# Bounds of Wo's magnitudes read during the V projection, a fresh split of weight chunks over the down tiles, g_rows at its own place, and GpSimd's rotations ahead of its first mask

**Profiler page.** One profiled execution on the slowest core, in us unless ns is written; L12 is line 12 of the kernel. 1 busy time (PEld: TensorE's weight loads), 2 busy tenths in 40 slices (PEclk: granted clock), 3 DMA queues, 4 the chain that ended last, 5 costly groups with the idle time before them and its releaser, 6 DMA issues.

```text
span 1022.1 us, 16047 instructions
## 1 busy us (share of the span) xinstructions
PE 995.4 (97%) x5048; PEld 514.9 (50%) x5048; DVE 719.8 (70%) x1613; ACT 644.7 (63%) x1548; POOL 422.5 (41%) x399
## 2 busy tenths in 40 slices
PE   7999899979999999999999999999999999999998
PEld 5444444435555554555555555455555545544444
DVE  6878674167787888787788787778868878954111
ACT  6675395557685885777677578577767856524310
POOL 1433120246554554455455355445545544324320
PEclk9999999989999999999999999999999999999999
DMA  9378795324252434354235244434422533330001
GB/s 365 159 286 326 284 350 186 99 89 123 78 175 73 130 117 142 93 157 131 76 109 155 88 131 128 144 94 144 135 82 94 155 109 114 105 133 1 0 21 62
DMA packets 87405, 139.06 MB, mean 136 GB/s; under 512 B 7680, under 2 KB 65792, under 8 KB 80160
## 3 DMA queue, kind: packets, MB, share of 16 engines
q1 hardware_dynamic: 87328, 138.12, 41.1%
HBM read 110.56 MB, written 27.53 MB: 135 GB/s over the span
## 4 chain that ended last, share of the span: by engine, by line
PE 90%; DMA 4%; DVE 2%; ACT 2%; issue 1%; SPq 1%; POOL 0%; POOLq 0%; ACTq 0%
PE bank_u L1626 31%; PE bank_t L1626 19%; PE bank_g L1682 8%; PE bank_u L536 7%; PE bank_d L1626 6%; PE bank_g L536 6%; PE bank_d L756 5%; PE bank_g L1100 4%; PE bank_d L536 2%; DMA stage<-in_w_q 1%; DMA raw<-in_w_gate 1%; PE bank_t L170 1%; DMA raw_k<-in_w_k 1%; DMA g_rows<-g_rows_dram 1%; PE bank_u L1119 0%
## 5 line engine op out<-in xcount | busy, mean ns | idle before, releaser
L1461 POOL TENSOR_TENSOR rot_sin<-rot_sin,rotary_and_mask 128x512 f32<-128x512 f32 x80 | 107.1, 1339 | 126.4 <-ACT rot_sin L1493 126.4
L1570 DVE SCALAR_TENSOR_TENSOR prob<-bank_d,stats,prob 128x128 f32<-128x128 f32 x384 | 106.9, 344 | 35.5 <-PE bank_d L1626 35.4
L1626 PE MATMUL bank_t<-ax_hi,wq_hi 128*128 128x512 f16 x256 | 97.8, 382 | 5.7 <-DVE rot_cos L1554 5.7
L1626 PE MATMUL bank_u<-wo_hi,z_t_hi 128*128 128x512 f16 x256 | 97.8, 382 | 5.7 <-DVE z L1578 4.1
L1682 PEld LDWEIGHTS bank_g<-v,prob 128*128 128x128 f32 x768 | 95.7, 192 | 9.1
L1476 POOL TENSOR_TENSOR sum_eps<-sumsq,eps 128x4 f32<-128x4 f32 x64 | 22.1, 346 | 187.3 <-ACT squares L1530 187.3
L1601 DVE SCALAR_TENSOR_TENSOR z_t_lo<-z,z_gain,z_t_hi 128x128 f16<-128x128 f32 x256 | 96.7, 439 | 2.8 <-ACT z_t_hi L1537 2.8
L1626 PE MATMUL bank_t<-ax_lo,wq_hi 128*128 128x512 f16 x256 | 97.8, 382 | 0.0
L1626 PE MATMUL bank_t<-ax_hi,wq_lo 128*128 128x512 f16 x256 | 97.8, 382 | 0.0
L1626 PE MATMUL bank_u<-wo_hi,z_t_lo 128*128 128x512 f16 x256 | 97.7, 382 | 0.0
L1626 PE MATMUL bank_u<-wo_lo,z_t_hi 128*128 128x512 f16 x256 | 97.6, 381 | 0.0
(11 more groups left out here) (204 smaller groups left out, 2334.4 us busy)
## 6 DMA issues: line engine op xcount, KB each, us to landing
g_rows<-g_rows_dram SPq DMA_DIRECT2D x32, 512.0 KB, 5.5
z_by_blocks<-z_blocks SPq DMA_DIRECT2D x64, 256.0 KB, 2.2
z<-z_by_blocks SPq DMA_DIRECT2D x256, 64.0 KB, 2.0
stage<-in_w_g SPq DMA_DIRECT2D x8, 1024.0 KB, 7.3
stage<-in_w_q SPq DMA_DIRECT2D x8, 1024.0 KB, 6.7
stage<-in_w_o SPq DMA_DIRECT2D x8, 1024.0 KB, 6.1
raw_qo<-in_w_q SPq DMA_DIRECT2D x8, 1024.0 KB, 4.8
raw_g<-in_w_g SPq DMA_DIRECT2D x8, 1024.0 KB, 5.5
```

The costliest lines, as they stand in the source:

```text
L1461: pool.tensor_tensor(rot_b[:, n % 2, :], rot_b[:, n % 2, :], sin, ALU.mult).then_inc(sin_done.sem, 1)
L1570: last = dve.scalar_tensor_tensor(out=p, in0=s_bank[n % 2][:, h * P:(h + 1) * P], scalar=dt(g, 2 * b + kc, h), in1=p, op0=ALU.mult, op1=AL ...
L1626: last = pe.matmul(out, a(k)[i], b(k)[j], start=k == k_range[0] and n == 0, stop=k == k_range[-1] and n == 2)
```

**Old kernel.**

| | us |
|---|---|
| median of three runs | 1026.81 (1025.47 to 1028.62) |
| the profiled execution | 1023.93 |
| its span | 1022.1 |
| TensorE busy | 995.4 |
| VectorE busy | 719.8 |
| ScalarE busy | 644.7 |
| GpSimd busy | 422.5 |

**Computes.**

```python
scale = jnp.mean(jnp.abs(w)); q = jnp.round(jnp.clip(w / (scale + EPS), -1.0, 1.0))   # ternary weights
out = _bitlinear(_bitlinear(h, w_gate) * _bitlinear(h, w_up), w_down)                 # feed-forward, twice
...
q = rope(h @ Wq.T); k = rope(h @ Wk.T); v = h @ Wv.T            # attention, h = layernorm(x)
dt = softplus(h @ Win.T + dt_bias); g = dt * -exp(A_log_bias); G = cumsum(g)   # per chunk of 128
y = (q k^T * exp(G_i - G_j), causal) (v * dt)  +  q exp(G) state
y = y / rms(y) * gnorm_w * silu(h @ Wg.T)
x = x + y @ Wo.T
```

**Modification.** Four things are changed.

The bound of Wo is split off as a batch of its own, `LATE`. Wo's eight chunks are summed in V, one each behind copies 2, 4, 5, 6, 7, 9, 10 and 11. SP issues the first three reads behind `first_loads` and the other five behind the stores of V's steps 4 to 8. A third `turn` follows V's step 13, a third `spread` its step 14, and `late` multiplies `inv_o`. ScalarE waits for it ahead of the first split of Wo.

`BY_STEP` hands the rest out anew. The up steps keep their chunks; the eight down tiles get 0, 2, 0, 0, 1, 1, 0, 1 sums and 1, 0, 1, 0, 1, 0, 1, 0 maxima.

ScalarE's splits of Wq and Wg move from behind copies 10 and 12 to behind copies 12 and 14.

`g_rows` gets room outside `GATE`, the wait for V's stores moves ahead of the first read of v, and GpSimd's prologue begins R0 R1 M0 where it began M0 R0 R1.

```diff
-BACK = "k", "q", "o", "g", "n"
+BACK = "k", "q", "g", "n"
+LATE = ("o",)
+BATCHES = FRONT, BACK, LATE
...
-BY_STEP = [(1, 1)] * 4 + [(1, 0)] + [(2, 1)] * 2 + [(1, 1), (0, 1)] + [(2, 0)] * 4
+BEFORE_V = 2 + 2 * KVH
+BY_STEP = [(1, 1)] * 4 + [(1, 0), (0, 1), (2, 0), (0, 1), (0, 0), (1, 1), (1, 0), (0, 1), (1, 0)] + [(1, 0)] * KVH
...
     def gather_back(self, dve, gnorm):
         top = self.top[1]
-        dve.wait_ge(self.chunk_summed, SUMMED)
+        dve.wait_ge(self.chunk_summed, 2 + KVH)
...
+    def gather_late(self, dve):
+        dve.wait_ge(self.chunk_summed, SUMMED)
+        dve.reduce_max(self.top[2][:, :], self.sums[:, 2 + KVH:SUMMED], AX).then_inc(self.top_ready, 1)
...
+    def late(self, dve, bank):
+        self.powers(dve, 2, bank)
+        dve.tensor_scalar(self.inv_o[:, :], self.inv_o[:, :], self.pow2[2][:, 0:1], None,
+                          ALU.mult).then_inc(self.ready, 1)
+        dve.wait_ge(self.ready, 3)
...
-        for c in range(IN_UP, len(STAGED)):
+        for c in range(IN_UP, BEFORE_V):
             scales.load(sp, c)
...
         first_loads(sp)
+        for c in range(BEFORE_V, BEFORE_V + SLOTS):
+            scales.load(sp, c)
         for n in range(NV):
...
+            if 4 <= n < 4 + KVH - SLOTS:
+                scales.load(sp, BEFORE_V + SLOTS + n - 4)
...
         v_copy(2)
+        scales.sum_step(act, UP_STEPS + NT)
         act.wait_ge(loaded["bias"], 16)
...
         for n in range(4, 8):
             v_copy(n)
+            scales.sum_step(act, UP_STEPS + NT + n - 3)
         act.wait_ge(cum_ready, 1)
...
         for n in range(9, NV):
             v_copy(n)
-            if n == 10:
+            if n < 12:
+                scales.sum_step(act, UP_STEPS + NT + n - 4)
+            elif n == 12:
                 early.scalar(act, 1)
-            elif n == 12:
+            elif n == 14:
                 act.wait_ge(g_stored, 16)
                 early.scalar(act, 2)
...
         own(dve.tensor_scalar(dt_out, dt_out, scales.score_gain[:, 0:1], None, ALU.mult))
+        scales.gather_late(dve)
+        scales.place_diagonal(dve, 2, banks["t"][0])
+        scales.late(dve, banks["t"][0])
...
             project_v(n)
+            if n == 13:
+                scales.turn(pe, 2, banks["t"][0])
+            elif n == 14:
+                scales.spread(pe, 2, banks["t"][0])
+        pe.wait_ge(scales.ready, 3)
...
-        "M0 R0 R1 R2 R3 M1 R4 R5 R6 M2 M3 M4 Y0 R7 Y1 W3 R8 M5 R9"),
+        "R0 R1 M0 R2 R3 M1 R4 R5 R6 M2 M3 M4 Y0 R7 Y1 W3 R8 M5 R9"),
...
-    g_rows = place("g_rows", [P, 2, REP, L], F32, GATE)
+    g_rows = sb("g_rows", [P, 2, REP, L])
...
+            if name == "o" and g == 0:
+                act.wait_ge(scales.ready, 3)
...
     def sync(sp):
         sp.wait_ge(handover.g_stored, 16)
-        for n in range(4):
-            sp.wait_ge(v_stored[n], 16 * 2 * NT // 4)
...
             elif what == "V":
+                if g == 0:
+                    for slot in range(4):
+                        sp.wait_ge(v_stored[slot], 16 * 2 * NT // 4)
```

More of the change, by code:

```diff
@@ L237, in __init__ @@
         self.v_sums, self.sums, self.g_max = tiny("v_sums", [P, KT]), tiny("abs_sums", [P, SUMMED]), tiny("g_max", [P, KVH])
-        self.top = [tiny(f"top{b}", [P, len(names)]) for b, names in enumerate((FRONT, BACK))]
+        self.top = [tiny(f"top{b}", [P, len(names)]) for b, names in enumerate(BATCHES)]
         self.row, self.diag = tiny("top_row", [len(BACK), 1]), tiny("top_diag", [len(BACK), len(BACK)])
-        self.pow2 = [tiny(f"pow2_{b}", [P, len(names)]) for b, names in enumerate((FRONT, BACK))]
-        self.scale = [tiny(f"scale_{b}", [P, len(names)]) for b, names in enumerate((FRONT, BACK))]
+        self.pow2 = [tiny(f"pow2_{b}", [P, len(names)]) for b, names in enumerate(BATCHES)]
+        self.scale = [tiny(f"scale_{b}", [P, len(names)]) for b, names in enumerate(BATCHES)]
         self.inv = tiny("inv_front", [P, len(FRONT)])
@@ L256, in of @@
     def of(self, name):
-        b = int(name in BACK)
-        n = (FRONT, BACK)[b].index(name)
+        b = [name in names for names in BATCHES].index(True)
+        n = BATCHES[b].index(name)
         return self.scale[b][:, n:n + 1]
@@ L352, in place_diagonal @@
     def place_diagonal(self, dve, b, bank):
-        n = (len(FRONT), len(BACK))[b]
+        n = len(BATCHES[b])
         dve.wait_ge(self.turned, b + 1)
@@ L359, in powers @@
     def powers(self, dve, b, bank):
-        n, p = (len(FRONT), len(BACK))[b], self.pow2[b]
+        n, p = len(BATCHES[b]), self.pow2[b]
         dve.wait_ge(self.spread_done, b + 1)
@@ L371, in front @@
                           ALU.mult).then_inc(self.ready, 1)
+    def late(self, dve, bank):
[3 more added lines that the diff above has]
+        dve.wait_ge(self.ready, 3)
     def back(self, dve, bank, gnorm):
         self.powers(dve, 1, bank)
-        k, q, o, g, n = (self.pow2[1][:, j:j + 1] for j in range(len(BACK)))
+        k, q, g, n = (self.pow2[1][:, j:j + 1] for j in range(len(BACK)))
         self.own(dve, dve.tensor_scalar(self.half_inv_g[:, :], g, 0.5 / (X_SCALE * W_SCALE), None, ALU.mult))
@@ L378, in back @@
         self.own(dve, dve.tensor_scalar(self.inv_o[:, :], g, n, 1.0 / (Z_BOUND * W_SCALE), ALU.mult, ALU.mult))
-        self.own(dve, dve.tensor_scalar(self.inv_o[:, :], self.inv_o[:, :], o, None, ALU.mult))
         self.own(dve, dve.reciprocal(self.z_gain[:, :], n))
```

11 lines of the change are left out of this document (5 added, 6 removed).

**Outcome.** Change in run time: -0.88%.

| | before | after |
|---|---|---|
| median, us | 1026.14 (1024.94 to 1028.62) | 1017.82 (1015.50 to 1018.56) |
| ratio | | 0.9912 [0.9887, 0.9937] |
| profiled execution | 1023.93 | 1015.50 |
| its span | 1022.1 | 1013.7 |

The change makes the kernel 8.3 us faster.

A forecast was written before the change was run, and what follows sets the result against it. TensorE, busy 995.4 of 1022.1 us, bounds the kernel; only its stalls and slow clock can be won. Down -7.6, V +5.0, clock +1.7, rotations -3.6, clock held -2.1: -6.6, from 1026.81 to 1020.2 us; range 1014.5 to 1024.8.

The forecast's parts named there:

- Each sign that I had given for being right: Profile after: V starts at 142 to 144.5, TensorE idles 1 to 4 us after V3, under 3 ahead of R3.
- Down projection: Before V: the stall behind ScalarE's wait for a Wq chunk goes, winning 7.6 us (6.5 to 9.1).
- Rival (c): Down projection: the chain of maxima keeps later chunks late, 5 of the 7.6 us stay lost; 1025.2 us, chance 0.06.
- V: With eight Wo chunks summed on ScalarE, V grows from 48.5 to 53.5 us, 5.0 lost.
- the two waits: In V: 2.5 us after V3, with o0's sum ahead of pre_t; 2.3 us after V8 for the cum copy.
- The clock: After V8 or ahead of R3: one of the two new stalls lets the clock fall, costing 1.7 us.
- The rotations: Into attention: R3 can start 9.9 us after V15's end, not 13.5; 3.6 us won, 2.1 more if clock holds.
- the 1.1 us that I called not to be had: Ahead of R3: VectorE's add stays at 1.74 us, contending with GpSimd's R1, so 1.1 us cannot be won.
- (a): V takes the sums almost free, costs 2 us, and no clock falls; 1015.5 us, chance 0.20.
- (b): Stalls only move: o0 later (+1.5), clock falls in both places, VectorE 1 us later in down tiles; 1024.8, chance 0.16.
- (d): In V, copies wait for stores queued behind chunks and V loses some 10 us; 1030.2 us, chance 0.08.
- The fourth stall: At 257.37, 3.79 us hanging on raw_k and z transfers in pass one; left alone, costed at nothing.

The follow-up runs named there:

- max_t3: Kernel after with the maximum of Wg's chunk 6 at down tile 3 instead of tile 4: 1015.78 us, 0.9902.
- old_tiles: Kernel after with the old hand-out of chunks to the down tiles, Wo staying in V: 1023.52 us, 0.9975.
- after_again: Kernel after, unchanged, profiled once more: 1017.27 us, 0.9907; profiled execution 1019.24.
- o0_first: Kernel after with Wo's chunk 0 read ahead of raw_k, raw_q, raw_g and the tables: 1017.30 us, 0.9906.
- attn_only: Kernel before with the attention parts alone (g_rows outside GATE, stores' wait moved, GpSimd R0 R1 M0): 1019.32 us, 0.9924.
- pool_only: Kernel before with GpSimd's order R0 R1 M0 alone: 1019.08 us, 0.9927.
- wg_13: Kernel after with ScalarE's split of Wg behind copy 13 instead of 14: 1016.31 us, 0.9897.
- all_four: Kernel after with pre_first, max_t3, wg_13 and the cum copy ahead of the sum of o4 together: 1009.38 us, 0.9839.
- split_only: Kernel after without its attention parts (g_rows back in GATE, wait at its old place, M0 first): 1025.56 us, 0.9990.
- pre_first: Kernel after with the sum of Wo's chunk 0 behind the copies of pre_t: 1016.42 us, 0.9914.
- five: all_four with o0_first added: 1009.21 us, 0.9823.

**Why the prediction was right.**

The forecast was 1020.2 with faster as the likeliest case. The median after is 1017.8, 2.4 us lower and inside the range. Each sign that I had given for being right is in the profile: V's first matmul at 142.5, no wait of ScalarE for a Wq chunk, idling behind V3 and V8 with ScalarE at a Wo chunk, the first `rot_sin` straight behind wg_lo, and under 3 us ahead of R3. By its steps:

**Down projection: right, in size and in both remainders.** I said 7.6 us with one transpose 0.3 and one 1.2 us late. Measured are 7.3, and waits of 0.27 and 1.07. The causes are the ones named. Timeline of VectorE after:

```profile
127.62 2.51 DVE L161 TENSOR_SCALAR xn_attn<-x,mean_var,rstd 128x512 f32<-128x512 f32 x1
130.05 1.27 DVE L1053 SCALAR_TENSOR_TENSOR wv_lo<-wv_raw,scale,wv_hi 128x1024 f16<-128x1024 f32 x1
131.25 2.27 DVE L320 TENSOR_REDUCE g_max<-stage 128x1 f32<-128x2048 f32 x1
...
204.66 1.73 DVE L1588 TENSOR_TENSOR rot_cos<-rot_cos,rot_sin 128x512 f32<-128x512 f32 x1 [2.55 <-POOL rot_sin L1491]
```

The normalize ended at 130.13, 0.28 us behind GpSimd's wv_lo (127.72, 2.13 us), as before, though it now took 2.51 us; then wv_lo and the maximum follow without a pause. max_t3 shows that this pair was what remained, and old_tiles that the spreading, not Wo's absence, removed the rest. Rival (c) is out: the chain of maxima kept nothing late.

**V: the mechanisms right, the two waits 0.6 us too small each.** The wait behind V3 was 3.08 against 2.5, the one ahead of G's transposes 2.85 against 2.3. Both are within the bounds given. For the first the term at fault is 2.7 us a MiB for the queue in flow: o0 was there 13.15 us after V's start, and I had put it at 12.5. For the second, o3 and o4 landed at 172.3 and 175.5 against 172.4 and 175.1. The rest of V, 0.6 us over the two waits, I had taken as 0.2. About 0.3 of it is the third turn and spread on TensorE, which I had called hidden: V9 to V15 take 18.8 us where they took 18.5.

**The clock: a term that did not come, and luck.** I took +1.7 us for one fall, behind the wait for cum or ahead of R3, and said that a fall behind V3 would be hidden. The second half is right: after_again shows it. The first is not: in neither trace of this kernel did the clock fall behind cum (2.85 and 1.77 us) or ahead of R3 (1.78 twice). Only o0_first shows a fall at cum, behind 3.34 us. So V cost 1.5 us more than I said and the clock 1.7 less, and that the two cancel is luck: the stages of the change give 6.7 us by the two traces where the sum said 6.6.

The medians differ by 8.3 us, 1.7 more than the sum, and 0.7 of the forecast's 2.4 us is its base: I added to a median of 1026.81, and with a fourth run it is 1026.14. Where the other 1.7 us lie is not shown, since only one execution of the kernel before was profiled. One candidate is the wait at V's third step, which attn_only and pool_only have with the code of before and the profiled execution before had not; the kernel after has a single sum there, of a chunk that had landed, and no such wait.

**The rotations: right.** R3 came 9.55 us after V15's end against 9.9 said, by the path that the prediction followed. Timeline of GpSimd after:

```profile
199.13 4.07 POOL L1430 TENSOR_TENSOR wg_lo<-raw_g,wg_hi 128x2048 f16<-128x2048 f32 x1 [18.30 <-ACT wg_hi L1424]
...
203.36 2.49 POOL L1491 TENSOR_TENSOR rot_sin<-rot_sin,rotary_and_mask 128x512 f32<-128x512 f32 x2
206.06 1.46 POOL L1503 TENSOR_TENSOR g_rows<-g_rows,rotary_and_mask 128x512 f32<-128x512 f32 x1 [0.22 <-DMA g_rows<-g_rows_dram]
```

R0 follows wg_lo, A0 takes 1.73 us next to R1 as said, the rows reach the mask 0.22 us late. The clock held, which gave the 2.1 (measured 1.9; full pace is 7.94 us for the 36 matmuls, as 7.77 leaves out the end of the last one). Behind this wait, 1.78 us or less, the clock held in every trace that has it. That A0 pays for its place next to R1 is shown from the other side too. Timeline of VectorE in pool_only, where R1 begins at 206.54, after A0:

```profile
205.40 0.69 DVE L1558 TENSOR_TENSOR rot_cos<-rot_cos,rot_sin 128x512 f32<-128x512 f32 x1 [0.75 <-POOL rot_sin L1461]
```

With wg_lo out of the way early, R1 waits for its data and A0 runs beside nothing, so the 1.1 us that I called not to be had is had in that kernel. pool_only adds what I had not seen: with Wg's split at its old place the whole wait is gone. Most of the 1.78 us that are left are a cost of moving that split from copy 12 to 14, as wg_13's 0.44 shows.

**The rivals.** (a), V almost free, is not what happened, but all_four shows that 2.7 us was to be had. (b), stalls that only move, did not come as I had put it: o0 was 0.65 us later and not 1.5, and the clock fell in neither of its two places. Its idea is what split_only shows: without the rotations' gain V and the g_rows read bring the kernel back level with before. (d), stores behind chunks, has its mechanism in four variants (pre_first, o0_first, all_four, five), copy 4 waiting 0.29 to 0.83 us for store 0; it stays at that, since a single copy meets it.

The fourth stall stayed (3.79 us before, 3.70 and 3.78 after), as costed.

**What to carry to other kernels.**

On an engine that works in order, look for what stands behind an instruction that waits for a transfer: a long sum that nobody needs soon made TensorE wait 3 us twice by standing one or two places ahead of a copy that it needed, and 0.7 us or less once it stood behind it. When a batch of work is moved off one stage, price the stage that receives it as closely as the one that is freed: here 7.3 us won came back as 6.5 lost. And try the cheapest part alone; one line of GpSimd's order was worth 7.1 us by itself, where all four parts gave 8.3.

**What the runs showed of the chip that was not expected.**

How long TensorE has stood does not by itself say whether its clock falls. I count the waits after 100 us in all fourteen traces. Behind waits of up to 1.8 us it never fell. Behind 1.99 us it fell in the kernel before; behind 2.14 (old_tiles), 2.17 (pool_only) and 2.49 (attn_only) at the same place it did not. Behind 2.32 us (attn_only, in V) it fell: 4.37 us for 12 matmuls where 2.76 is full pace. Behind 2.85 (after) and 2.94 (pre_first) it held. From 3.00 us on it fell behind every wait, the fourth one included, but for two, 3.08 and 3.70 us, and both of these are in the profiled execution after. Its second execution fell at both places. A fall costs 0.9 to 2.6 us in the 12 matmuls behind it (3.68 to 5.30 us), so one profiled execution can differ by some microseconds from the next without any change in the kernel. What decides between the two stays open.

The first three stores of V, 256 KB each and issued behind three chunks of 1 MiB, landed 17.1, 15.3 and 13.0 us after their issue in the kernel after, though the last store ahead of the g_rows read takes 2.28 us alone in split_only. In these traces a short transfer pays for the queue that it stands in.
